# A masked attention bias for eight heads, made by GpSimd alone in four passes

**Trace summary.** The page is one execution under the profiler, slowest core; times in us unless marked ns, Lnnn a source line. Parts: engine busy times, 40 slices in busy tenths (PEclk is TensorE's granted clock), DMA queues, the critical chain, the costliest instruction groups (busy, mean ns, idle before and its releaser), DMA issues.

```text
span 457.8 us, 9657 instructions; the slowest of 8 cores (455.3 to 457.8 us)
## 1 busy us (share of the span) xinstructions
PE 433.1 (95%) x3792; PEld 383.7 (84%) x3792; DVE 353.0 (77%) x721; ACT 278.6 (61%) x480; POOL 112.4 (25%) x193
## 2 busy tenths in 40 slices
PE   8788899999999989999999999999999999999995
PEld 7676678878878878698988998889998899988995
DVE  5767899899899996866675878557766778857776
ACT  3327999899899788643537565434454645546552
POOL 2120630220220110230000576304450045400443
PEclk9999999999999999999999999999999999999999
DMA  6699601101108501251124220500000000000001
GB/s 170 172 216 196 146 0 49 47 2 48 47 3 242 141 3 34 93 185 53 40 57 162 93 93 5 134 2 1 0 1 0 2 1 1 0 1 2 24 24 46
DMA packets 18829, 29.08 MB, mean 64 GB/s; under 512 B 3544, under 2 KB 13152, under 8 KB 18784
## 3 DMA queue, kind: packets, MB, share of 16 engines
q1 hardware_dynamic: 18768, 28.46, 22.8%
q10 hardware_dynamic: 16, 0.00, 0.0%
HBM read 21.11 MB, written 1.05 MB: 48 GB/s over the span
## 4 chain that ended last, share of the span: by engine, by line
PE 68%; DVE 14%; ACT 9%; issue 4%; DMA 3%; POOL 2%; SPq 0%; DVEq 0%; ACTq 0%
PE heads_ps_t L1662 7%; PE heads_ps_o L1676 6%; PE att_ps_t L500 5%; PE att_ps_o L404 4%; PE att_ps_o L405 4%; PE att_ps_o L406 4%; PE att_ps_s L404 4%; PE att_ps_s L405 4%; PE att_ps_s L406 4%; PE heads_ps_s L1636 4%; DVE heads_score L1750 3%; ACT heads_prob L1573 3%; DMA q_stack<-mask 1%; DVE dir_y L985 1%; DMA proj_w_raw<-L_gnn_wk 1%
## 5 line engine op out<-in xcount | busy, mean ns | idle before, releaser
L1750 DVE CUSTOM_DVE_ANT_0 heads_score<-heads_ps_s,bias_bias 128x1024 f32<-128x1024 f32 x64 | 77.7, 1216 | 10.4 <-PE heads_ps_s L1636 10.4
L1573 ACT ACTIVATE heads_prob<-heads_score,heads_row_min 128x1024 f32<-128x1024 f32 x64 | 73.5, 1149 | 20.1 <-DVE heads_row_min L1750 18.7
L1662 PEld LDWEIGHTS heads_ps_t<-ident,heads_prob 128*128 128x128 f32 x512 | 57.9, 140 | 23.0 <-ACT heads_prob L1573 10.7
L1662 PE MATMUL heads_ps_t<-ident,heads_prob 128*128 128x128 f32 x512 | 68.3, 275 | 7.5 <-DVE heads_attT_lo L1770 2.5
L346 ACT ACTIVATE att_prob_hi<-att_ps_t 128x512 fp32r<-128x512 f32 x48 | 26.2, 596 | 49.8 <-PE att_ps_t L500 49.8
L1636 PE MATMUL heads_ps_s<-k_stack,q_stack 96*128 96x512 f32 x128 | 45.0, 433 | 3.1 <-DMA q_stack<-mask 1.6
L1081 POOL TENSOR_TENSOR bias_bias<-bias_bias,bias_edges 128x1024 f32<-128x1024 f32 x8 | 19.2, 2397 | 111.2 <-DVE bias_bias L1067 111.2
L1756 DVE COPY heads_probT<-heads_ps_t 128x512 f32<-128x512 f32 x64 | 43.8, 685 | 0.3 <-PE heads_ps_t L1662 0.2
L404 PE MATMUL att_ps_o<-v_hi,att_prob_hi 128*128 128x256 f32 x144 | 41.6, 289 | 0.0
L405 PE MATMUL att_ps_o<-v_lo,att_prob_hi 128*128 128x256 f32 x144 | 40.1, 279 | 0.0
L406 PE MATMUL att_ps_o<-v_hi,att_prob_lo 128*128 128x256 f32 x144 | 40.0, 278 | 0.0
(11 more groups left out here) (335 smaller groups left out, 1153.0 us busy)
## 6 DMA issues: line engine op xcount, KB each, us to landing
bias_bias<-adj SPq DMA_DIRECT2D x8, 512.0 KB, 3.4
mask<-adj SPq DMA_DIRECT2D x4, 1024.0 KB, 5.4
dir_adj_sb<-adj_turned SPq DMA_DIRECT2D x8, 512.0 KB, 3.5
k_stack<-mask SPq DMA_DIRECT2D x12, 256.0 KB, 5.8
q_stack<-mask SPq DMA_DIRECT2D x6, 384.0 KB, 7.2
mask<-L_gnn_w SPq DMA_DIRECT2D x2, 1024.0 KB, 9.5
x_a<-x SPq DMA_DIRECT2D x4, 256.0 KB, 4.6
out<-x_a SPq DMA_DIRECT2D x8, 128.0 KB, 1.7
```

The lines of the kernel that those rows point to most:

```text
L1573: act.activation(prob[n % 2][:], score[n % 3][:], ACT.Exp, bias=row_min[n % 3][:], scale=-1.0, accum_out=sums[g % 3][:, h:h + 1]).then_inc ...
L1662: mm = pe.transpose(bank("turn", n, k)[:, c * P:(c + 1) * P], prob[n % 2][:, at:at + P], ident[:])
L1750: dve.tensor_tensor_reduce(score[n % 3][:], ps_s[n % 2][:], bias.bias[g % 2][:], 1.0, 3.0e38, ALU.add, ALU.min, row_min[n % 3][:]).then_in ...
```

**Old kernel.**

- time, median of 3 runs: 460.82 us (459.48 to 461.08)
- the profiled execution's own time: 459.57 us
- its span on the slowest core (core 6): 457.8 us
- busy over the whole span: PE / DVE / ACT / POOL: 95% / 77% / 61% / 25%
- mean granted TensorE clock, eight cores: 0.994 to 1.000 of full speed
- heads stage, first to last score addition on VectorE: 35.1 to 170.1 us
- VectorE's masks for the bias: 8 of 683 ns
- ScalarE's squares for the bias: 16 of 622 ns
- GpSimd's differences for the bias: 8 of 2397 ns

**Computes.**

```python
def _L0_gnn_ref(x, adj_matrix, edge_attr_matrix, ...):   # called with adj for both
    residual = x
    nx = _ln(x, ln1_g, ln1_b)
    q = (nx @ wq + bq).reshape(b, s, H, HD).transpose(0, 2, 1, 3)     # H = 8, HD = 32, s = 1024
    k = (nx @ wk + bk).reshape(b, s, H, HD).transpose(0, 2, 1, 3)
    v = (nx @ wv + bv).reshape(b, s, H, HD).transpose(0, 2, 1, 3)
    adjf = adj_matrix.astype(jnp.float32)
    bias = jnp.where(adj_matrix > 0, 0.1 * edge_attr_matrix * adjf, -jnp.inf)[:, None]
    scores = jnp.einsum('bhqd,bhkd->bhqk', q, k) / np.sqrt(HD) + bias
    attn = jax.nn.softmax(scores, axis=-1)
    out = jnp.einsum('bhqk,bhkd->bhqd', attn, v)
    out = out.transpose(0, 2, 1, 3).reshape(b, s, d)
    x1 = residual + (out @ wo + bo)
    ...                                                               # MLP, then the other layers
```

**Change tried.** GpSimd makes the whole bias: it scales the adjacency rows into `edges`, turns the rows into the mask in place, squares `edges` and subtracts. ScalarE's two half squares and VectorE's mask are taken out of their streams. The buffers, the loads and the places of `make_bias` in GpSimd's stream stay as they are.

```diff
--- before.py
+++ after.py
@@ -1054,31 +1054,22 @@
         self.edges = [sb(f"edges{j}", [P, N]) for j in range(2)]
         self.bias = [sb(f"bias{j}", [P, N]) for j in range(2)]
         self.adj_in = [nc.alloc_semaphore(name=f"{tag}_adj_in{j}") for j in range(2)]
-        self.mask_made, self.edge_made, self.bias_made = (
-            nc.alloc_semaphore(name=f"{tag}_{n}") for n in ("mask_made", "edge_made", "bias_made"))
+        self.bias_part, self.bias_made = (nc.alloc_semaphore(name=f"{tag}_{n}") for n in ("bias_part", "bias_made"))
 
     def load(self, sp, g):
 
         sp.dma_start(self.bias[g % 2][:].bitcast(I32), self.adj_t[g]).then_inc(self.adj_in[g % 2], 16)
 
-    def make_mask(self, dve, g):
-
-        dve.wait_ge(self.edge_made, 2 * g + 2)
-        dve.tensor_scalar(self.bias[g % 2][:], self.bias[g % 2][:].bitcast(I32), 0.0, BIG, ALU.is_le, ALU.mult).then_inc(self.mask_made, 1)
-
-    def make_edges(self, act, g, part):
-
-        act.wait_ge(self.adj_in[g % 2], 16 * (g // 2 + 1))
-        if g >= 2:
-            act.wait_ge(self.bias_made, g - 1)
-        half = slice(part * self.N // 2, (part + 1) * self.N // 2)
-        act.activation(self.edges[g % 2][:, half], self.bias[g % 2][:, half].bitcast(I32), ACT.Square, scale=EDGE ** 0.5)\
-           .then_inc(self.edge_made, 1)
-
     def make_bias(self, pool, g):
 
-        pool.wait_ge(self.mask_made, g + 1)
-        pool.tensor_tensor(self.bias[g % 2][:], self.bias[g % 2][:], self.edges[g % 2][:], ALU.subtract).then_inc(self.bias_made, 1)
+        bias, edges = self.bias[g % 2][:], self.edges[g % 2][:]
+        pool.wait_ge(self.adj_in[g % 2], 16 * (g // 2 + 1))
+        pool.tensor_scalar(edges, bias.bitcast(I32), EDGE ** 0.5, 1.0, ALU.mult, ALU.mult).then_inc(self.bias_part, 1)
+        pool.wait_ge(self.bias_part, 3 * g + 1)
+        pool.tensor_scalar(bias, bias.bitcast(I32), 0.0, BIG, ALU.is_le, ALU.mult).then_inc(self.bias_part, 1)
+        pool.tensor_tensor(edges, edges, edges, ALU.mult).then_inc(self.bias_part, 1)
+        pool.wait_ge(self.bias_part, 3 * g + 3)
+        pool.tensor_tensor(bias, bias, edges, ALU.subtract).then_inc(self.bias_made, 1)
 
 
 def stack_chunk(sp, stack, parts, order, landed, c, cols):
@@ -1276,9 +1267,6 @@
                     act.activation(zT_hi[:, :, ts], ring[n % RING][:].rearrange("p (c n) -> p c n", c=DC), ACT.Identity).then_inc(high, 1)
                 else:
                     high_part(act, tile)
-                if tile == ("Q", 1, 0):
-                    for part in range(2):
-                        bias.make_edges(act, 0, part)
 
         def tensor(pe):
             def shift_columns(i):
@@ -1449,8 +1437,6 @@
                                       ALU.add).then_inc(low, 1)
                 else:
                     low_part(dve, tile)
-                if tile == ("Q", 1, 0):
-                    bias.make_mask(dve, 0)
 
         return FirstStage(sync, gpsimd, scalar, tensor, vector, low, high, AT, project_late, high_late, low_late)
 
@@ -1603,8 +1589,6 @@
                 if n == LAST:
                     att_high(T - 2)
                 evacuate(n)
-                if h in (1, 2) and g < T - 1:
-                    bias.make_edges(act, g + 1, h - 1)
                 if g == T - 1 and h >= H // 2 and h - H // 2 < first_norm.tiles:
                     first_norm.normalise(act, h - H // 2)
             for k in range(2):
@@ -1792,8 +1776,6 @@
                     average(g - 1)
                 if g > 1 and h == 1:
                     add_residual(g - 2)
-                if h == 2 and g < T - 1:
-                    bias.make_mask(dve, g + 1)
 
                 if g == T - 2 and h >= H // 2 and h - H // 2 < first_norm.tiles:
                     dve.wait_ge(x_done, h - H // 2 + 1)
```

**Predicted.** TensorE was taken to bound the heads stage's steady state, a loop through ScalarE and VectorE row tile 0. From 460.8 us, 1.05 (row tile 0) and 0.9 (six others) were subtracted: 458.9 us, range 456.3 to 461.8.

**After the run.** Change in run time: +0.43%.

The changed kernel took 462.42 us (median of 9 runs, 461.65 to 463.18) against 460.42 us for the kernel before (median of 9 runs, 459.35 to 461.08). The ratio is 1.0043, with a 95% interval of 1.003 to 1.0056: it is slower by 0.43%, where 458.9 us (456.3 to 461.8) was forecast.

The account below looks back on a forecast made before the run.

Parts of the forecast that it names:

- I expect no contention: Heads stage: VectorE's additions stay within 1190 to 1225 ns beside GpSimd's work, so nothing was counted for contention.
- the bias of row tile 0 can start earlier: Start of GpSimd's work: the first row tile's bias can begin earlier than before; no time was counted for it.
- 1.05 us in row tile 0: Row tile 0, heads stage: without squares and mask, three exponential intervals should each take 1.74 us, saving 0.39 + 0.26 + about 0.4.
- 0.15 us in each of six others: Other six row tiles: only the mask delays an exponential, mostly hidden behind the weighted sum; 0.9 us saved in all.
- The three exponentials of row tile 0 that were named: ScalarE, row tile 0: intervals of 2.13 and 2.00 us and a third just ahead should all become 1.74 us.
- GpSimd keeps up: Bias chain: load 3.4 us plus four passes 9.6 us is 13.0 of some 19 us available, leaving 6 us.
- The even price of 2.40 us for each: GpSimd's four bias passes: each priced like the difference, 2.40 us, together 9.6 us.
- The strongest way to be slower: GpSimd integer passes of about 5.5 us make a 19.2 us chain, holding up row tiles: 464 us; over 0.5% slower: 0.10.

**Why the prediction was wrong.**

**The main cause.** The change made the kernel 0.43% slower (462.42 against 460.42 us) because GpSimd's passes for the first row tiles moved forward, from 28 us to 14 us, into a stretch where VectorE normalises the input and scales and splits the weights from SBUF to SBUF. There a VectorE instruction can wait while a GpSimd pass runs: the normalisation took 2.29 instead of 0.74 us, the second weight split 2.57 instead of 1.08 us, and the first score addition came 2.9 us later (36.8 against 33.9 us, mean of eight cores). The heads stage gave back 1.5 us of that. With the first row tile alone made the old way, and the other seven by GpSimd, no GpSimd pass met this stretch, and the kernel took 458.80 us against 460.56 us, faster by 0.36%. With five extra arithmetic passes put into the same stretch of the old kernel, whose results nothing used, it took 466.23 us against 460.50 us.

**The step that failed** was "VectorE's additions stay within 1190 to 1225 ns although GpSimd works beside some of them, so I expect no contention". The observation is true, and it was true after the change (1189 to 1225 ns). But those additions take one operand from PSUM, and they were taken for all of VectorE's work. So the sum had nothing for contention, where the runs showed 2.9 us in the stage before the heads. The prediction said in the next sentence that the bias of row tile 0 can start earlier, and took it for harmless; it did not ask what VectorE does at that time.

**How VectorE is held.** A weight split, which has two inputs in SBUF, started within a GpSimd subtraction and ended 0.93 us after it, nearly its whole length of 1.08 us; GpSimd's next pass, 1.05 us elsewhere, then took 1.76 us. The Trainium skill, page "SBUF — State Buffer", section "SBUF: two separate sides", says that VectorE and GpSimd share one pair of SBUF ports by a lock, "not a bandwidth split": GpSimd's instruction and a VectorE instruction that needs the second pair, or that has two inputs in SBUF, exclude each other, and the later one waits for the whole of the earlier. The weight split agrees. The mask pass does not agree in full: a scaling of SBUF data ran in 0.60 us, its normal length, wholly inside a mask pass of 3.63 us, 1.1 us after that pass began. The measurement decides: here the mask pass held VectorE in about its first 0.9 us. In the old kernel with three extra mask passes it also held a scaling near its end (started 2.6 us into a pass, it took 2.26 instead of 0.61 us), while a weight split from 2.2 to 3.3 us into one ran in its normal 1.08 us.

**The gain was rightly found, and wrongly shared out.** Forecast were 1.05 us in row tile 0 and 0.15 us in each of six others, 1.95 us in all. The three exponentials of row tile 0 that were named gave 1.06 us. Measured by the starts of the weighted sums on core 3, from the first addition to the first weighted sum it is 18.90 us before and 17.72 after, so 1.2 us gained; over the next two weighted-sum groups 16.64 against 16.25, so 0.4 us; and over the next ten 86.03 against 86.02, nothing. There the mask was hidden whole, and the 0.15 us for each row tile were not there. The heads stage gained 1.5 us.

**GpSimd keeps up.** This step held. The four passes take 1.05 + 3.63 + 1.89 + 2.39 = 8.96 us, against 9.6 us forecast, and no row tile waited for its bias. The even price of 2.40 us for each was wrong in both directions. The strongest way to be slower was named as late row tiles, from integer passes of 5.5 us; they took 1.05 and 3.63 us. The time did end on the slower side, but not in that way.

**A lower TensorE clock adds to it on some cores.** In the profiled execution of the changed kernel four of eight cores show a granted clock of 0.50 to 0.59 in some stretch between 18 and 30 us; the kernel before, and the one with row tile 0 made the old way, show 1.00 there on every core. On core 5 of the changed kernel, one of the two slowest, TensorE waited 2.32 us behind the delayed weight split, and then the granted clock was 0.55 and 0.59 from 26 to 30 us, near the lower of its two levels (1.2 of 2.4 GHz). Not all of that core's low clock comes from the change: it also shows 0.64 and 0.51 from 12 to 16 us, a fall that began before GpSimd's first pass at 14.72 us, and the kernel before has the like on core 2. Over the timed runs, 26 of 72 core spans of the changed kernel had a mean clock under 0.9935, against 5 of 184 of the kernel before. Such cores of the changed kernel had a mean span of 459.7 us, those at 0.997 and more 457.6 us. The kernel's time is that of its slowest core. How much of the 0.43% the clock makes was not isolated, but most of the delay is there without it: the four cores that kept the full clock in both profiled executions (1, 3, 4 and 7) made the first addition at 36.4 against 33.8 us, and their spans were 457.8 against 456.3 us in the mean.

**Left open.** The part behind the heads is 0.3 us longer in the changed kernel, and not in the one with row tile 0 made as before; the difference arises in the first half of the MLP, and no run was made for it. What the passes for row tile 1 cost by themselves is open as well: with them alone held back until the first scores the kernel took 462.33 us, no less than the changed kernel, but more of its cores fell to the low clock. A kernel with the four passes for row tile 0 held until VectorE's last weight split took 461.00 us against 460.50 us: the collisions were gone, but the first addition then waited for the bias, on core 3 until 34.75 us, and came 1.1 us later than before in the mean.

**What to carry to other kernels.**

Before work is given to GpSimd, look at what VectorE does at the time when GpSimd will start, not at the time when the result is needed: a pass that loses its dependencies moves forward, and here it moved by 14 us into a stretch where VectorE works from SBUF to SBUF. A VectorE instruction that reads PSUM beside GpSimd is no evidence for one that does not. Where only the first of several equal pieces collides, leave that piece on its old engines: that turned 0.43% slower into 0.36% faster.

**What the runs showed of the hardware that was not expected.**

GpSimd's passes over 128x1024 elements have four different prices: 1.05 us for two multiplications by constants with integer input, 1.89 us for a product of a tensor with itself, 2.39 us for a difference of two tensors, 3.63 us for a comparison and a multiplication with integer input. The longest disturbed VectorE least for its length: 11.07 us of it cost nothing measurable (ratio 1.001, 0.9989 to 1.0032), while 12.4 us of the tensor-tensor passes cost 1.6% (0.85% to 2.4%), with single VectorE entries, of two instructions, going from 0.61 to 4.24 us.
